# Two units at a time in the looped batches of an attention and expert kernel

## What was changed

The looped batches go by two units. TensorE runs both weighted sums back to back into the two halves of Ob, then both scores of the units four and five ahead. The value product goes to S[:, 0, 0, :], the first bank of even units' scores, and one stands in every pair. The copies out of Ob take both units at once. The projection of a looped batch goes to Ob instead of Rb. The maxima of two units follow each other, and the reciprocals are issued apart from them. The first sum moves from the lead-in into the loop, exponentials and scaling of unit 3 move into the lead-in; the last batch keeps its order by single units.

```diff
 # before, TensorE, looped batches
-                for p in range(1, UNITS):
-                    with_values = p in (1, 2) or p in (5, 6) and not last
...
-                        scores(b, p + 3, None)
...
-                            value(b, p + 1, Rb[:, :])
...
-                        next_transposes(p)
...
-                        qk(b + 1, p - 1, Rb)
...
-                    attend(b, p)
...
-                project(b, S[:, 1, 0, :] if last else Rb)
-                if not last:
-                    attend(b + 1, 0)
-                    pe.wait_ge(y_sb, b + 1)
-                    qk(b + 1, UNITS - 1, Rb)
 # after
+        def later(b, p):
+            return (b, p) if p < UNITS else (b + 1, p - UNITS)
+            def body(b):
+
+                for j in range(UNITS // 2):
+                    if j:
+                        transposes(b, 2 * j + 1, None)
+                        pe.wait_ge(qk_lo, UNITS * (b + 1) + 2 * j - 1)
+                        qk(b + 1, 2 * j - 1, Rb)
+                    pe.wait_ge(exp_done, UNITS * b + 2 * j + 3)
+                    value(b if j < 2 else b + 1, (j + 2) % VP, S[:, 0, 0, :])
+                    pe.wait_ge(qk_lo, UNITS * (b + 1) + 2 * j)
+                    qk(b + 1, 2 * j, Rb)
+                    transposes(*later(b, 2 * j + 2), None)
+                    if j == 0:
+                        pe.wait_ge(y_sb, b + 1)
+                    for p in (2 * j, 2 * j + 1):
+                        attend(b, p, 2 * j)
+                    pe.wait_ge(v_sb, VP * b + 3 + j)
+                    for p in (2 * j + 4, 2 * j + 5):
+                        scores(*later(b, p), None)
+                transposes(b + 1, 1, None)
+                pe.wait_ge(qk_lo, UNITS * (b + 2) - 1)
+                qk(b + 1, UNITS - 1, Rb)
+                project(b, Ob)
+
 # the sum
-            def attend(b, p):
+            def attend(b, p, first=None):
...
-                pe.wait_ge(o_lo, UNITS * b + p + 1)
+                side = 0 if first is None else p - first
+                pe.wait_ge(o_lo, UNITS * b + p - side + 1)
...
-                        last = pe.matmul(Ob[h * DH:(h + 1) * DH, 0:N], V[:, k, head * DH:(head + 1) * DH],
+                        last = pe.matmul(Ob[h * DH:(h + 1) * DH, side * N:(side + 1) * N], V[:, k, head * DH:(head + 1) * DH],
 # ScalarE, looped batches after
+            def value_copy(b, j):
+                i = (j + 2) % VP
+                c = b if j < 2 else b + 1
+                values(c, i, S[:, 0, 0, :])
...
+                for j in range(UNITS // 2):
+                    if j:
+                        exps(*later(b, 2 * j + 2), None)
+                        qk_part(b + 1, 2 * j - 1, Rb[:, :])
+                        probabilities(b, 2 * j + 1)
+                        exps(*later(b, 2 * j + 3), None)
+                    value_copy(b, j)
+                    qk_part(b + 1, 2 * j, Rb[:, :])
+                    probabilities(*later(b, 2 * j + 2), attended=UNITS * b + 2 * j + 1)
+                    o_pair(b, 2 * j)
+                exps(b + 1, 2, None)
+                qk_part(b + 1, UNITS - 1, Rb[:, :])
+                probabilities(b + 1, 1)
+                exps(b + 1, 3, None)
+                y_copy(b, Ob)
 # VectorE, looped batches after
+                for j in range(UNITS // 2):
+                    if j:
+                        maxima(None, later(b, 2 * j + 2))
+                        qk_part(b + 1, 2 * j - 1, Rb[:, :])
+                        probabilities(b, 2 * j + 1)
+                        maxima(None, later(b, 2 * j + 3))
+                    qk_part(b + 1, 2 * j, Rb[:, :])
+                    probabilities(*later(b, 2 * j + 2), attended=UNITS * b + 2 * j + 1)
+                    maxima(later(b, 2 * j + 4), None)
+                    maxima(later(b, 2 * j + 5), None)
+                    o_pair(b, 2 * j)
+                maxima(None, (b + 1, 2))
+                qk_part(b + 1, UNITS - 1, Rb[:, :])
+                probabilities(b + 1, 1)
+                maxima(None, (b + 1, 3))
```

More of the change, by code:

```diff
@@ L340, in _ @@
             last.then_inc(wout_lo, 1)
+            scale(0, 3)
             for t in range(0, TILES, 2):
@@ L369, in gap, with last_body @@
                 pool.tensor_tensor(ge[:], euler[:], gd[:], ALU.pow).then_inc(ge_ok, 1)
-            def body(b, last):
+            def body(b):
+                for j in range(1, UNITS // 2):
+                    for p in (2 * j + 2, 2 * j + 3):
+                        scale(*later(b, p))
+                    if j == 1:
+                        pool.wait_ge(v_mm, VP * (b + 1))
+                        pool.sem_inc(pool_past, 1)
+                        for r in range(2):
+                            pool.tensor_copy(ctxV[:, r, :, :], ctxT[:, r, :, bass.ds((b + 1) * M, M)]).then_inc(ctxV_ok, 1)
+                scale(b + 1, 2)
+                scale(b + 1, 3)
+            def last_body(b):
                 for p in range(1, UNITS):
-                    if p + 2 < UNITS:
+                    if 1 < p < UNITS - 2:
                         scale(b, p + 2)
[L376 to L384, removed]
+                    if p in (3, 5):
                         tail_power(0, (p - 3) // 2)
-                    if last:
-                        split_lo(*{1: (0,), 2: (1, 2), 3: (3,), 4: (), 5: (4,), 6: (5, 6, 7), 7: (8,)}[p])
-                if not last:
-                    scale(b + 1, 2)
+                    split_lo(*{1: (0,), 2: (1, 2), 3: (3,), 4: (), 5: (4,), 6: (5, 6, 7), 7: (8,)}[p])
             with pool.Fori(0, B - 1) as b:
-                body(b, False)
-            body(B - 1, True)
+                body(b)
+            last_body(B - 1)
             gap(0)
@@ L466, in values, with probabilities @@
                 act.activation(V[:, kt, half * 512:(half + 1) * 512], bank, ACT.Copy).then_inc(v_sb, 1)
-            def probabilities(b, p, both=False):
+            def probabilities(b, p, both=False, attended=None):
                 act.wait_ge(t_done, UNITS * b + p + 1)
+                if attended is not None:
+                    act.wait_ge(pv_done, attended)
                 if both:
@@ L477, in o_part, with o_pair @@
                 act.activation(O[:, 0, p, :], Ob[:, 0:N], ACT.Copy).then_inc(o_hi, 1)
+            def o_pair(b, p):
+                act.wait_ge(pv_done, UNITS * b + p + 2)
+                act.activation(O[:, 0, p:p + 2, :].rearrange("p c n -> p (c n)"), Ob[:, :], ACT.Copy).then_inc(o_hi, 2)
+            act.sem_inc(y_sb, 1)
             wq_part(0)
@@ L509, in _ @@
             probabilities(0, 1)
+            exps(0, 3, None)
             def input_transposed(c, bank):
@@ L532, in split_hi @@
                     act.activation(part(h, 0), raw(h), ACT.Copy).then_inc(w_hi, 1)
-            def body(b, last):
-                def next_probabilities(p):
-                    if p + 1 < UNITS:
-                        probabilities(b, p + 1, last and p + 1 in BOTH)
-                    elif not last:
-                        probabilities(b + 1, 0)
-                for p in range(1, UNITS):
-                    with_values = p in (1, 2) or p in (5, 6) and not last
[L544 to L555, removed]
-                        input_transposed(0, S[:, 0, 1, :])
[L557 to L561, removed]
@@ new lines, in value_copy, with y_copy, body @@
+            def value_copy(b, j):
+                i = (j + 2) % VP
+                c = b if j < 2 else b + 1
+                values(c, i, S[:, 0, 0, :])
+            def y_copy(b, bank):
+                act.wait_ge(out_mm, b + 1)
+                act.sem_inc(act_past, 1)
+                act.activation(yT[:, bass.ds(N * b, N)], bank[:, 0:N], ACT.Copy).then_inc(y_sb, 1)
+            def body(b):
+                for j in range(UNITS // 2):
[13 more added lines that the diff above has]
+                y_copy(b, Ob)
@@ new lines, in last_body @@
+            def last_body(b):
+                for p in range(1, UNITS):
+                    o_part(b, p - 1)
+                    if 1 < p < UNITS - 2:
+                        exps(b, p + 2, None)
+                    if p in (1, 2):
+                        values(b, p + 1, Rb[:, :])
+                    if p + 1 < UNITS:
+                        probabilities(b, p + 1, p + 1 in BOTH)
+                    if p == 7:
+                        input_transposed(0, S[:, 0, 1, :])
+                    if p < UNITS - 1:
@@ L562, in body @@
                         split_hi(*{1: (0, 1), 2: (2,), 3: (3,), 4: (4, 5), 5: (6, 7), 6: (8,)}[p])
                 o_part(b, UNITS - 1)
[L564 to L572, removed]
@@ L573, in body @@
-                act.activation(yT[:, bass.ds(N * b, N)], (S[:, 1, 0, :] if last else Rb)[:, 0:N], ACT.Copy).then_inc(y_sb, 1)
-                if not last:
-                    qk_part(b + 1, UNITS - 1, Rb[:, :])
+                start_sum(0, S[:, 0, 1, :])
+                split_hi(9)
+                act.activation(spare[:], mhalf[:, 0:1], ACT.Gelu)
```

(95 more changed lines are left out.)

## The program it belongs to

```python
q = _split_heads(jnp.einsum('bnd,df->bnf', x, Wq))          # B=4, N=256, DIM=128, 16 heads of 64
kv = jnp.einsum('bmc,cf->bmf', context, Wkv)                 # M=256, CTX=256
k, v = ...                                                   # each with one null key/value in front
sim = jnp.einsum('bhid,bhjd->bhij', q * scale, k)
attn = jax.nn.softmax(sim, axis=-1)
out = jnp.einsum('bhij,bhjd->bhid', attn, v)
out = jnp.einsum('bnf,fd->bnd', out, Wout)
out = layernorm(out) * ln_scale + ln_bias
x = x + out        # x was normalized before the queries
x = x + mixture_of_experts(layernorm(x))   # 8 experts, top 2, exact gelu, layernorm behind
```

## The kernel as it stood

| what | value |
|---|---|
| time, median of 3 (lowest to highest) | 313.47 us (312.57 to 313.83) |
| the profiled execution: its own time, its span | 314.64 us, 312.7 us |
| mean granted TensorE clock | 0.978 |
| busy: PE, PEld, DVE, ACT, POOL | 92%, 74%, 73%, 71%, 39% |
| busy from 100 to 120 us, of 20: PE, DVE, ACT, POOL | 20.00, 15.13, 15.79, 8.31 |
| busy from 120 to 140 us, of 20: PE, DVE, ACT, POOL | 19.49, 11.77, 13.01, 6.11 |
| reduction of one unit's scores on DVE, and each small DVE operation beside it | 1222 ns, about 165 ns |
| exponentials of one unit on ACT, first to last (four with their sums, and a small one ahead) | 104.01 to 106.03 us |
| PEld's idle time ahead of its loads for the group of scores and of sums, 100 to 105 us | 0.39 us, 0.17 us |
| chain that ended last: PE, DVE, ACT, issue | 63%, 15%, 11%, 6% |

### One profiled run, no edit

The page is one execution under the profiler, slowest core; times in us unless marked ns, Lnnn a source line. Parts: engine busy times, 40 slices in busy tenths (PEclk is TensorE's granted clock), DMA queues, the critical chain, the costliest instruction groups (busy, mean ns, idle before and its releaser), DMA issues.

```text
span 312.7 us, 5956 instructions
## 1 busy us (share of the span) xinstructions
PE 287.2 (92%) x1940; PEld 230.3 (74%) x1940; DVE 227.9 (73%) x581; ACT 223.3 (71%) x573; POOL 122.2 (39%) x215
## 2 busy tenths in 40 slices
PE   5877999999999999999999985999998979999991
PEld 5776887787787788787887763777886767877870
DVE  2798487877467775578583578786889876299886
ACT  3665577877577785678784788689999755868960
POOL 2696377524235424235422767927102610010001
PEclk9798999999999999999999999999999979999997
DMA  7910600000000000000000022422212100221220
GB/s 210 398 40 1 199 6 2 0 2 0 2 0 0 0 0 0 0 0 0 0 0 2 0 69 67 134 71 74 62 36 60 40 0 2 67 69 36 69 67 34
DMA packets 7763, 14.23 MB, mean 46 GB/s; under 512 B 944, under 2 KB 1968, under 8 KB 7744
## 3 DMA queue, kind: packets, MB, share of 16 engines
q1 hardware_dynamic: 7456, 13.67, 13.7%
q10 hardware_dynamic: 288, 0.32, 0.3%
HBM read 13.43 MB, written 0.56 MB: 45 GB/s over the span
## 4 chain that ended last, share of the span: by engine, by line
PE 63%; DVE 15%; ACT 11%; issue 6%; POOL 1%; DMA 1%; SPq 1%; DVEq 0%; ACTq 0%; POOLq 0%
PE Rb L613 20%; PE Ob L666 9%; PE Tb L653 8%; PE S L613 7%; PE S L641 7%; ACT V L587 6%; PE Tb L883 5%; DVE QK L946 4%; PE Tb L613 2%; DMA V<-in_wq 1%; ACT big L532 1%; DVE xn L961 1%; ACT QK L591 1%; ACT Pr L457 1%; DVE xn L968 1%
## 5 line engine op out<-in xcount | busy, mean ns | idle before, releaser
L314 POOL TENSOR_SCALAR Pr<-Pr,rden 128x256 f32<-128x256 f32 x128 | 59.2, 483 | 91.2 <-DVE rden L1045 91.2
L457 ACT ACTIVATE Pr<-S,nm 128x256 f32<-128x256 f32 x128 | 58.8, 480 | 0.0
L946 DVE TENSOR_TENSOR QK<-V,QK 128x512 fp32r<-128x512 f32 x64 | 41.9, 687 | 12.7 <-ACT QK L591 12.6
L587 ACT ACTIVATE V<-S,cols_sb 128x512 f32<-128x512 f32 x64 | 43.1, 674 | 10.8 <-PE S L613 8.0
L613 PE MATMUL S<-xn2T,big 128*128 128x512 f32 x192 | 48.3, 400 | 0.2 <-ACT V L587 0.2
L883 PE MATMUL Tb<-QK,big 128*128 128x512 f32 x180 | 44.2, 395 | 0.1
L613 PEld LDWEIGHTS S<-xn2T,big 128*128 128x128 f32 x192 | 36.3, 192 | 8.5 <-ACT V L587 1.0
L591 ACT ACTIVATE QK<-V 128x512 fp32r<-128x512 f32 x64 | 40.5, 632 | 2.9
L1033 DVE TENSOR_REDUCE mx<-S 128x4 f32<-128x1024 f32 x32 | 39.1, 1222 | 2.2 <-PE S L641 0.8
L883 PEld LDWEIGHTS Tb<-QK,big 128*128 128x128 f32 x180 | 33.8, 190 | 8.1 <-issue 0.9
L360 POOL TENSOR_TENSOR rstd<-ve,mhalf 128x2 f32<-128x2 f32 (+1 forms) x9 | 8.3, 927 | 75.2 <-DVE ve L956 75.2
(11 more groups left out here) (164 smaller groups left out, 419.0 us busy)
## 6 DMA issues: line engine op xcount, KB each, us to landing
Wraw<-in_w_t SPq DMA_DIRECT2D x16, 256.0 KB, 3.0
Pr<-cw_scratch SPq DMA_DIRECT2D x16, 256.0 KB, 3.3
Wraw<-in_wv SPq DMA_DIRECT2D x2, 512.0 KB, 8.8
PT<-in_wk SPq DMA_DIRECT2D x1, 768.0 KB, 7.1
acc<-in_wout SPq DMA_DIRECT2D x1, 512.0 KB, 10.1
V<-in_wq SPq DMA_DIRECT2D x1, 384.0 KB, 5.3
x_sb<-in_x SPq DMA_DIRECT2D x1, 384.0 KB, 7.5
yT<-in_ctx_t SPq DMA_DIRECT2D x1, 384.0 KB, 8.0
```

The source lines that it names most:

```text
L314: last = pool.tensor_scalar(Pr[:, p % 2, h, q, :], Pr[:, p % 2, h, q, :], rden[:, p % 4, h * QT + q:h * QT + q + 1], 1.0, ALU.mult, ALU.mult)
L457: last = act.activation(Pr[:, p % 2, h, q, :], S[:, p % 2, h, q * M:(q + 1) * M], ACT.Exp, bias=nm[:, p % 4, i:i + 1], scale=SCALE, accum_ ...
L587: act.activation(Hf[:, f, :], Hb[f], ACT.Gelu, bias=b1_sb[:, place(u)[0] * FC + f:place(u)[0] * FC + f + 1]).then_inc(gelu_done, 1)
L946: return dve.tensor_tensor(dst, full, hi.bitcast(F32), ALU.subtract)
```

## Measured

Slower: a run takes 3.1% more time than it did.

| what | after |
|---|---|
| time, median of 4 (lowest to highest) | 323.63 us (323.3 to 324.22); the kernel before, over 4 runs, 313.65 us |
| ratio to before, 95% interval | 1.0314 (1.0262 to 1.0366) |
| the profiled execution: its own time, its span | 323.3 us, 321.4 us |
| mean granted TensorE clock | 0.981 |
| chain that ended last: PE, DVE, ACT, issue | 46%, 22%, 17%, 9% |

A forecast was written before the change was run, and what follows sets the result against it. TensorE was taken to bound the looped batches. From 313.5 us, 8.3 us were added for nine pairs at 10.3 instead of 9.37 us and 0.7 taken off at batch ends: 321 us, shaded to 320, range 314 to 325.

The forecast's parts named there:

- The pair before the change: TensorE in the looped batches: a value-free unit of 3.83 us plus one with a value product of 5.54, 9.37 us together.
- The chain's length: Even unit, from end of scores through reduction, small operations and exponentials: 3.9 us, TensorE having 2.9 us to fill it; period 10.3.
- 0.3 us saved per pair by fewer switches: TensorE in the loop: switches between kinds of products come once per pair, 0.15 us saved on each of two, work about 9.1.
- The wait belongs to the value product and its bank: TensorE in the loop: the value product waits for the exponentials of the even unit just scored, the next scores behind it.
- The projection starts 1.3 us late: Batch's end: the low copy of the sums stands behind two reductions on VectorE, delaying the projection by about 1.3 us.
- The rest of the batch around the projection: Batch boundary: late projection set against waits the old boundary had too; no more than -0.7 us over three batches after savings.
- The sum, 321, shaded to 320: Whole kernel: 313.5 + 8.3 - 0.7 = 321 us, then lowered to a prediction of 320 us.
- The strongest way to be faster, 307 us: Loop: exponentials finish before TensorE's 2.9 us of filling; 0.55 us saved in 12 pairs, no wait; faster by over 0.5%: 0.14.

## Afterwards

### Why the prediction was right in direction and range, and where its sum was off

The forecast was 320 us, slower than 313.5, range 314 to 325. Measured were 323.6 against 313.65 us, inside the range, with a loss of 10 us where 6.5 were forecast.

The main cause, as it was forecast: with both scores of a pair of units issued at the end of the pair, TensorE has less independent work (its cover) than the even unit needs to pass the maxima and the exponentials. It waits for ScalarE's exponentials nine times, 10.3 us in all. Shown by the runs: with the even unit's scores alone moved ahead of the two sums (and its maxima ahead of one copy on VectorE), those nine waits went and the kernel took 315.05 us, 8.6 us less, with the value product still in the score bank.

Step by step:

- **The pair before the change, taken as 9.37 us.** Wrong: 9.60 us. The forecast read the first group of scores from a row that the start of its window had cut (99.78 us, ten products); the whole group of twelve starts at 99.55 us, and the next pair at 109.15.
- **The chain's length, 3.9 us against 2.9 us of cover, period 10.3 us.** Right: the period measured 10.43, 10.35 and 10.32 us for three pairs in a row (starts of scores at 90.94, 101.37, 111.72 and 122.04). So nine pairs lose 9 x (10.37 - 9.60) = 6.9 us, where the forecast had 8.3 from its short pair. The wait is 1.11 us at TensorE, 1.31 at its weight loads.
- **0.3 us saved per pair by fewer switches.** Right in size: 0.35 us measured. Over twelve pairs that is 4.2 us, a bit under a third of the 14.1 us that the waits cost.
- **The wait belongs to the value product and its bank.** The prediction put it so, and this is too narrow. With value products, copies and their wait left out of the loop, a pair at full clock still took 10.31 us; the wait (now 22.9 us) stood at the next query/key product. Two chains are about equally long: the exponentials release the bank, and on ScalarE they stand ahead of the copy of the query/key product, so that the next query/key product, into the same bank as the one before, waits for them too. The Trainium skill, page "TensorE: Matmul & The Clock Gate", section "Architectural detail: the array is 16× 32×32, not 1× 128×128", has ScalarE and VectorE as strict first-in-first-out engines, and the trace of the changed kernel agrees: the copy at 95.67 us starts when the exponentials are over, although its operand was ready about a microsecond before.
- **The projection starts 1.3 us late.** Right: 1.26 us, three times, 3.8 us. With VectorE's low copy put between the two maxima the wait was gone and the kernel took 319.2 us.
- **The rest of the batch around the projection, -0.7 us over three batches.** Wrong in sign: three pairs of about 10.37 us leave 44.45 - 31.1 = 13.35 us of the batch for the rest, and three of 9.60 us left 42.05 - 28.8 = 13.25. That is +0.3 us over three batches: the wait before the projection took back all that was saved there.
- **The sum, 321, shaded to 320.** For the loop 7.6 us were forecast and 7.2 measured by the copies to yT, one per looped batch. That they come so close is luck in part: the pairs were put 1.4 us too high and the rest 1.0 us too low. The step that failed is that nothing was counted outside the steady loop: a wait of 0.6 us for yT at the start of the last batch, and 0.9 us more in the expert part (from the first addition to acc to the last, 86.1 to 87.0 us), in code that the change doesn't touch. TensorE's waits there are longer by as much (for cw 1.1 us, before 0.6; for the low parts of QK 1.0, before 0.6); why is open. The shading by 1 us went the wrong way. The last 1.3 us lie between the spans' difference (8.7) and the medians' (10.0), within what executions of one kernel differ by.
- **The strongest way to be faster, 307 us**, asked for exponentials that end within the cover. With the even scores ahead of the sums and the low copy between the maxima both kinds of wait were gone and the time was 313.96 us against 314.14 for the kernel before, a ratio of 0.9983 (0.9949 to 1.0016): no gain that can be measured. In that order only the sums are still paired.

### What to carry to other kernels

Before grouping like work on the busiest engine, lay the longest dependent chain of one item (here scores, maxima, exponentials, the next product) beside the independent work that the new order leaves between its ends. A few tenths saved per group are lost when the cover falls short by a microsecond. When a wait shows up behind a shared bank, look at the order of the engine that releases it too: other work queued behind the same instruction can take the wait over. Here moving one group of scores, with the reduction that belongs to it, gave 8.6 us with every bank shared as before; another bank was not tried. And when a period is read from a timeline, see that its first group is whole: a count of ten among twelves is a group cut by the window.

### What the runs showed of the hardware

- Grouping gave 0.19 us for two groups of twelve 64-row products and 0.16 us for two groups of eight 64-column products, each against two single groups.
- Waits of 1.1 to 1.3 us once a pair left the granted clock at 1.00 in the loop of the changed kernel. With the value products left out the waits were 2.5 us once a pair, and the clock fell behind some of them: after the one that ended at 97.08 us the stretch from 98.0 to 102.6 us had a mean clock of 0.68, so part of it at the lower level of 1.2 GHz, and the same sixteen sums took 2.02 us in start-to-start time (100.64 to 102.66) where they took 1.88. The next stretch was at 1.00 again, in spite of a wait of 2.51 us in it. That the waits bring the clock down is not shown: with both edits of the order made and no such wait left in the loop, it fell too (0.66 from 175 to 180 us), behind more than ten microseconds of products with no wait among them. With this work of TensorE left out (and two copies added on ScalarE ahead of the loop) the kernel was 3.9 us slower.
- One small VectorE operation (128x4) took 2.17 us instead of 0.16 while a GpSimd pass of 2.79 us over x_sb ran beside it, in the kernel with the even scores ahead of the sums. It ended 0.02 us after the pass did; that the pass is the cause is not shown.
